# A graph attention layer: two steps gather from x, indices are loaded three steps ahead, ScalarE's order is changed

**Profiler page.** How to read it: one execution, slowest core, us unless ns; L and a number is a source line. 1 busy time by engine, 2 the same in 40 slices (tenths; PEclk the granted TensorE clock), 3 DMA queues, 4 the chain that set the end, 5 groups by cost and what they waited for, 6 DMA issues and landing times.

```text
span 3093.5 us, 45039 instructions
## 1 busy us (share of the span) xinstructions
PE 1598.4 (52%) x11357; PEld 1352.5 (44%) x11357; DVE 1263.0 (41%) x7377; ACT 1405.7 (45%) x3896; POOL 1583.9 (51%) x1674
## 2 busy tenths in 40 slices
PE   4255555555555555555555545555555555555455
PEld 3244444444444444444444444444444444444444
DVE  2244344444433444443344444344444334444444
ACT  2244444444444444444444444444444444444445
POOL 3545555555555555555555555555555555555551
PEclk6555555555555555555555555555555555555555
DMA  5112222222221222222122222222222222222220
GB/s 176 55 54 60 61 55 60 59 58 59 59 61 55 60 59 59 58 59 61 55 60 59 58 60 59 60 56 60 59 59 59 60 59 57 59 59 59 58 61 23
DMA packets 169471, 187.56 MB, mean 61 GB/s; under 512 B 126210, under 2 KB 126422, under 8 KB 169443
## 3 DMA queue, kind: packets, MB, share of 16 engines
q0 software_dynamic: 53280, 109.22, 12.3%
q1 hardware_dynamic: 115185, 77.11, 8.9%
q10 hardware_dynamic: 978, 0.91, 0.1%
HBM read 177.02 MB, written 10.07 MB: 60 GB/s over the span
## 4 chain that ended last, share of the span: by engine, by line
PE 38%; issue 37%; DVE 15%; ACT 6%; another core or an unknown queue 3%; DMA 1%; DVEq 0%; ACTq 0%; SPq 0%
PE ps_acc L905 24%; PE ps_hd L862 7%; ACT weight L726 5%; DVE hot L1106 4%; DVE ps_row L1149 3%; DVE edge L1128 2%; PE ps_row L874 2%; PE ps_acc L920 2%; DVE edge L1117 1%; PE ps_acc L904 1%; PE ps_spare L911 1%; DVE dst_rel L1080 1%; DVE edge_max L1159 1%; PE ps_misc L915 1%
## 5 line engine op out<-in xcount | busy, mean ns | idle before, releaser
L582 POOL DMA_INDIRECT got<-table,src_i x1665 | 1582.9, 951 | 1448.0 <-issue 1330.2
L905 PE MATMUL ps_acc<-got,weight 128*128 128x65 f32 x3330 | 794.0, 422 | 285.5 <-ACT weight L726 157.4
L905 PEld LDWEIGHTS ps_acc<-got,weight 128*128 128x128 f32 x3330 | 735.2, 329 | 359.4 <-DVE sums L1178 208.4
L862 PE MATMUL ps_hd<-h,hotT 128*128 128x64 bf16 x4995 | 389.9, 240 | 876.1 <-issue 843.0
L862 PEld LDWEIGHTS ps_hd<-h,hotT 128*128 128x128 bf16 x4995 | 337.6, 132 | 938.6 <-issue 889.7
L696 ACT ACTIVATE edge<-edge 128x256 f32<-128x256 f32 (+1 forms) x444 | 176.8, 398 | 1191.2 <-DVE edge L1117 1051.8
L726 ACT ACTIVATE weight<-hot,arg 128x128 f32<-128x128 bf16 x1665 | 506.3, 384 | 4.6 <-DVE arg L1165 4.6
L1149 DVE TENSOR_TENSOR_SCAN ps_row<-row_gap,row_max,ps_row 1x256 f32<-1x256 f32 x109 | 80.9, 743 | 721.5 <-PE ps_row L874 721.5
L1128 DVE CUSTOM_DVE_ANT_0 edge<-edge,ps_hd 128x64 f32<-128x64 f32 x1665 | 268.7, 215 | 138.6 <-ACT edge L696 76.3
L1212 DVE RECIPROCAL rstd<-std 128x1 f32<-128x1 f32 x111 | 18.1, 163 | 732.5 <-issue 575.8
L847 PE MATMUL ps_hot<-ident,hot 128*128 128x128 bf16 x1665 | 218.4, 309 | 157.4 <-DVE hot L1106 139.0
(11 more groups left out here) (117 smaller groups left out, 1360.4 us busy)
## 6 DMA issues: line engine op xcount, KB each, us to landing
edge<-in_edge_attr SPq DMA_DIRECT2D x111, 480.0 KB
got<-table,src_i POOLq DMA_INDIRECT x1665
table<-hx SPq DMA_DIRECT2D x12, 512.0 KB
hw<-table SPq DMA_DIRECT2D x111, 32.0 KB
xw<-in_x SPq DMA_DIRECT2D x111, 32.0 KB, 2.0
out<-y_out SPq DMA_DIRECT2D x111, 32.0 KB
x_piece<-in_x SPq DMA_DIRECT2D x3, 768.0 KB, 6.4
row_i<-in_dst SPq DMA_DIRECT2D x110, 1.0 KB
```

The lines of the kernel that those rows point to most:

```text
L582: pool.indirect_dma_start(got[b.four][:, g, 0:2 * D], None, table, bass.IndirectOffsetOnAxis(ap=src_i[b.four][:, g:g + 1], axis=0))\
L862: last = pe.matmul(expanded(g), hotT[b.two][:, g, :], h3[b.two][:, part, :], start=(part == 0), stop=(part == 2))
L905: last = pe.matmul(a_sum, weight[:, g, :], got[b.four][:, g, D:2 * D + 1], start=(g == 0), stop=(g == TILES - 1))
```

**Starting point.**

| | before |
|---|---|
| median of 3 runs | 3093.39 us (3090.44 to 3104.48) |
| profiled execution, its own time / span | 3095.28 / 3093.5 us |
| TensorE busy | 1598.4 us (52%) |
| VectorE busy | 1263.0 us (41%) |
| ScalarE busy | 1405.7 us (45%) |
| GpSimd busy | 1583.9 us (51%), 1,665 gathers |
| chain that ended last | PE 38%, issue 37%, DVE 15%, ACT 6% |
| TensorE's granted clock | 0.505 of full speed |

**Task.**

```
h      = x @ Watt.T + batt
e      = leaky_relu(sum(h[dst] * tanh(h[src] + edge_attr)) / 8)
alpha  = softmax of e over the edges of each target
neigh  = segment_sum(x[src] * alpha, dst)
y      = leaky_relu((x + neigh) @ W1.T + b1 + (x * neigh) @ W2.T + b2)
out    = layernorm(x + y)
```

**Patch.**

- The gathers of windows 0 and 1 take rows of x from the input, ahead of the table, and only the x half of their buffers is filled by them. Eight steps are added to the head, which transpose the gathered rows, project them and write h into the other half.
- SyncE loads indices three steps ahead (`far`) in place of two, ahead of the load of h; the load waits for the scores and ids of the window four earlier. The first three windows' indices are loaded by ScalarE's queue at the start.
- ScalarE does `set_ids` and the last tanh of a step ahead of `copy_sum_prod`, `copy_carry` and `deviation`; VectorE does `normalise_nodes` last in a step.
- In the final window VectorE forms the neighbours ahead of the bias of the window before, and `dense` waits for that bias.

```diff
     STEPS = [range(a, min(a + STEP, BLOCKS)) for a in range(0, BLOCKS, STEP)]
+    EARLY_STEPS = [(w, c) for w in range(2) for c in range(NC)]
+    HEAD_STEPS = len(STEPS) + len(EARLY_STEPS)
     CHECK_STEP, FALLS_STEP, BRANCH_STEP = 5, 9, 10
     PIECE = STEP * (len(STEPS) // PIECES)
-    TURNS = (FINAL - 2) // BUFS
+    TURNS = (FINAL - 3) // BUFS
...
+        def head_shape(s):
...
+            if s < len(STEPS):
+                return P, len(STEPS[s]) * D
+            return D, len(CHUNKS[EARLY_STEPS[s - len(STEPS)][1]]) * P
...
             def turn(t, k):
-                step(*(at_block(t, k + j) for j in (-3, -2, -1, 0, 1, 2)))
+                step(*(at_block(t, k + j) for j in (-3, -2, -1, 0, 1, 2, 3)))
...
+        def final(b):
+            return b.known and b.n == FINAL
...
-            def step(third, before, prev, b, nxt, ahead):
+            def step(third, before, prev, b, nxt, ahead, far):
                 stores_at = base_at(third) if exists(third) else None
...
                     load_nodes(b, nodes_at)
+                if exists(far) and follows(far, 3):
+                    if follows(far, BUFS):
...
+                        sp.wait_ge(consts, 5)
+                        sp.wait_ge(scored[NC - 1], far.n - (BUFS - 1))
+                        sp.wait_ge(ids_set, far.n - (BUFS - 1))
+                    load_indices(far)
                 if exists(ahead) and follows(ahead, 2):
...
                     sp.wait_ge(h_left_set, ahead.n - 1)
-                    load_indices(ahead)
                     load_h(ahead, h_at)
...
+            for b in (at_block(0, n) for n in range(2)):
+                pool.wait_ge(index_in[b.four], 32)
+                for c, tiles in enumerate(CHUNKS):
+                    for g in tiles:
+                        pool.indirect_dma_start(got[b.four][:, g, D:2 * D], None, x,
+                                                bass.IndirectOffsetOnAxis(ap=src_i[b.four][:, g:g + 1], axis=0))\
+                            .then_inc(gathered[b.four][c], 16)
             pool.wait_ge(consts, 5)
-            def gather(third, before, prev, b, nxt, ahead):
-                if not exists(b):
+            def gather(third, before, prev, b, nxt, ahead, far):
+                if not exists(b) or not follows(b, 2):
                     return
...
-            for n in range(2):
+            for n in range(3):
                 load_indices(at_block(0, n))
...
-                n = len(STEPS[s]) * D
+                p, n = head_shape(s)
                 act.wait_ge(xT_ps, s + 1)
...
                     act.wait_ge(h_ps, s - 1)
-                act.activation(xT[s % 2][:, 0:n], ps_hd[s % 2][:, 0:n], ACT.Copy).then_inc(xT_sb, 1)
+                act.activation(xT[s % 2][0:p, 0:n], ps_hd[s % 2][0:p, 0:n], ACT.Copy).then_inc(xT_sb, 1)
...
-            for s in range(len(STEPS)):
+            for s in range(HEAD_STEPS):
                 copy_xT(s)
...
-            def step(third, before, prev, b, nxt, ahead):
+            def step(third, before, prev, b, nxt, ahead, far):
                 if exists(b):
...
                     weigh(prev, 1)
+                if exists(b):
+                    set_ids(b)
+                    tanh(b, 3)
                 if exists(before):
...
                     deviation(third)
-                if exists(b):
-                    tanh(b, 3)
-                    set_ids(b)
...
+            def transpose_early(s):
+                w, c = EARLY_STEPS[s - len(STEPS)]
+                pe.wait_ge(gathered[w][c], 16 * len(CHUNKS[c]))
+                pe.wait_ge(xT_sb, s - 1)
+                for k, g in enumerate(CHUNKS[c]):
+                    last = pe.transpose(ps_hd[s % 2][0:D, k * P:(k + 1) * P], got[w][:, g, D:2 * D], ident[:, :])
+                last.then_inc(xT_ps, 1)
...
                     pe.wait_ge(h_sb, s - 1)
-                for k in range(0, len(STEPS[s]), 2):
-                    last = pe.matmul(ps_sc[s % 2][:, k * D:(k + 2) * D], xT[s % 2][:, k * D:(k + 2) * D],
-                                     watt2T[:, :], start=True, stop=True)
+                if s < len(STEPS):
+                    for k in range(0, len(STEPS[s]), 2):
+                        last = pe.matmul(ps_sc[s % 2][:, k * D:(k + 2) * D], xT[s % 2][:, k * D:(k + 2) * D],
+                                         watt2T[:, :], start=True, stop=True)
+                else:
+                    for k in range(len(CHUNKS[EARLY_STEPS[s - len(STEPS)][1]])):
+                        last = pe.matmul(ps_sc[s % 2][:, k * D:(k + 1) * D], xT[s % 2][0:D, k * P:(k + 1) * P],
+                                         watt2T[0:D, 0:D], start=True, stop=True)
                 last.then_inc(h_ps, 1)
-            for s in range(len(STEPS)):
-                transpose_x(s)
+            for s in range(HEAD_STEPS):
+                if s < len(STEPS):
+                    transpose_x(s)
+                else:
+                    transpose_early(s)
                 if s == 0:
...
                         .then_inc(head_ps, 1)
-            project(len(STEPS) - 1)
+            project(HEAD_STEPS - 1)
             pe.wait_ge(w12_in, 32)
...
                 pe.wait_ge(spT_sb, b.n + 1)
+                if final(b):
...
+                    pe.wait_ge(own["z1"], b.n)
                 pe.matmul(a_out, sum_prodT[:, :], w12T[:, :], start=True, stop=True).then_inc(out_ps, 1)
...
             pe.wait_ge(numbers_set, 1)
-            pe.wait_ge(h_sb, len(STEPS))
+            pe.wait_ge(h_sb, HEAD_STEPS)
             pe.transpose(row_iota, numbers, ident16[:, :]).then_inc(iota_ps, 1)
-            def step(third, before, prev, b, nxt, ahead):
+            def step(third, before, prev, b, nxt, ahead, far):
                 if exists(third):
...
+            def step_early(s):
...
+                w, c = EARLY_STEPS[s - len(STEPS)]
+                a, z = cols(c)
+                dve.wait_ge(h_ps, s + 1)
+                dve.tensor_tensor(got[w][:, a:z, 0:D], ps_sc[s % 2][:, 0:(z - a) * D].rearrange("p (b d) -> p b d", d=D),
+                                  batt_bc[:, :].rearrange("p (a d) -> p a d", a=1).to_broadcast([P, z - a, D]),
+                                  ALU.add).then_inc(h_sb, 1)
...
             dve.wait_ge(batt_in, 16)
-            for s in range(len(STEPS)):
-                step_h(s)
+            for s in range(HEAD_STEPS):
+                if s < len(STEPS):
+                    step_h(s)
+                else:
+                    step_early(s)
                 if s == CHECK_STEP:
...
             dve.wait_ge(iota_ps, 1)
-            dve.wait_ge(h_sb, len(STEPS))
+            dve.wait_ge(h_sb, HEAD_STEPS)
...
-            def step(third, before, prev, b, nxt, ahead):
+            def step(third, before, prev, b, nxt, ahead, far):
                 if exists(prev):
...
                     exponents(prev)
+                if final(before):
+                    dve.wait_ge(out_ps, third.n + 1)
+                    dve.wait_ge(xw_in[before.four], (before.fours + 1) * 16)
+                    neighbours(before, xw[before.four][:, :])
                 if exists(third):
...
                     dot(b, 1)
-                if exists(before):
+                if exists(before) and not final(before):
                     dve.wait_ge(xw_in[before.four], (before.fours + 1) * 16)
...
                     dot(b, 2)
-                if exists(third):
-                    normalise_nodes(third)
                 if exists(b):
...
                     set_gaps(b)
+                if exists(third):
+                    normalise_nodes(third)
```

**Outcome.** The edit cost 21.8% of the run time.

| | before | after |
|---|---|---|
| median of 10 runs each, same chip | 3090.32 us (3087.68 to 3104.77) | 3768.5 us (3766.03 to 3772.12) |
| ratio after / before, 95% interval | | 1.2185 [1.2167, 1.2203] |
| span of the profiled execution | 3093.5 us | 3768.0 us |
| TensorE / VectorE / ScalarE busy | 1598.4 / 1263.0 / 1405.7 us | 1626.6 / 1243.2 / 1375.5 us |
| GpSimd busy | 1583.9 us | 1578.4 us |

The account below looks back on a forecast made before the run. The prediction took the gathers, their drain and the wait to their next start to pace each step, near 27 us. It summed 3093 + 200 (steps) - 20 to near 3270 us, range 2990 to 3450.

Parts of the forecast that it names:

- the gathers pace the step: Steady step: 15 gathers take 18.7 us, about 21.5 us with drain, plus 5.3 us to the next start, near 27 us.
- the run of gathers in the head: Head of the kernel before: 40 gathers back to back end at 99.3 us, and ScalarE stands until 106.60.
- the single matmuls in the step looked at: Steady step, while gathers run: single expansion matmuls come 1.9 us or more apart, although their operands are there.
- the wait for indices would turn into a wait for the buffer: Before a step's gathers: they would wait for the first sums of the step before, 6.6 us behind the old start.
- a step would grow by some 2 us: Steady steps: 7 to 8 us from drain to next gathers in place of 5.3, or 200 us in 104 steps.
- engines starved of instructions: While gathers run: their transfers starve what feeds the other engines with instructions, so TensorE gets little done; no separate size.
- the head would gain 10 us or lose 20: Head: 30 gathers (38 us) leave the stretch but slow the table's building; 10 us gained to 20 lost.
- the end would gain 10 us: End of the kernel: one more step runs without gathers, 10 us gained.
- the order of ScalarE and VectorE was off the chain: Steady steps: the reordered ScalarE and VectorE work is off the chain of gathers and buffer wait; no size given.
- The strongest way to the other side: Steady steps: TensorE reaches the next sums while gathers run, the step keeps its length, about 3040 us; faster given 0.37.

**Why the prediction had the direction and missed the size.**

The main cause of the loss: with the indices there a step earlier, the gathers of a window start as soon as the first sums of the window four earlier have freed its buffer. That point lies 12.0 us behind the drain of the gathers before; the landing of the indices, on which they started until then, lies 5.0 us behind it. While gathers run and drain, some 21.5 us, the chain of a step stands still, so the later start lengthens each step from 27.1 to 33.4 us. The early load alone, put into the kernel before, took 3799.6 us where the kernel before took 3130.3; the changed kernel with the early load taken out took 3173.1.

- **That the gathers pace the step, and that they hold the other engines while they run.** Right for the steps. With 8 of 15 gathers the changed kernel took 2753.6 us in place of 3768.5, and in its last windows, without gathers, a step took 17.5 us and less. Two readings were rough: the run of gathers in the head has 45 gathers and not 40, and VectorE went on once in it, at 66.74 us, long before its end at 99.26; and the single matmuls in the step looked at came 1.4 to 2.8 us apart, not all 1.9 or more.
- **That the wait for indices would turn into a wait for the buffer.** Right: of 2101.9 us that GpSimd stood idle ahead of its gathers in the changed kernel, 1623.9 us were ended by TensorE's sums.
- **That a step would grow by some 2 us.** Here the prediction failed: it grew by 6.3 us. The prediction had read the buffer's wait about right, 6.6 us later than the old start of the gathers (measured: 12.0 - 5.0 = 7.0), and then given most of it back, because TensorE was thought to work ahead during the gathers, by about 55 matmuls, on the way to the next sums. TensorE did work ahead on record: in a steady step of the changed kernel, with gathers from 1502.15 to 1520.60 us, its row transposes stand at 1507.06. But VectorE's scan, which waits for them, started at 1523.69, when the gathers had drained. Work done ahead whose result doesn't arrive shortens nothing. So the whole way to the first sums, over the scan, the maxima and the weights, lay behind the drain: 12.0 us where 7 to 8 were foreseen. 105 steps of 6.3 us are 659 of the 674.5 us.
- **That the reason was engines starved of instructions.** The records speak against it. In that step of the changed kernel VectorE's 18.06 us ahead of the scan ended with a signal: in the trace's semaphore updates, TensorE's signal of the first expansion came at 1523.63 and that of the row transposes behind it at 1523.67, 0.04 us apart. In a step without gathers the two came 0.43 us apart (3713.79 and 3714.22), and the transposes alone take some 0.6 us on record. So in all likelihood both had been done long before, and their signals came late together. The Trainium skill, Perfetto Trace Analysis, "Summary: the profiler window per engine type", states that a matmul's end in the profile is estimated, and that a DMA whose descriptors GpSimd makes ends there with its descriptors, the movement of its data being hidden. The trace agrees: VectorE went on 16 us behind the recorded end of the transposes, and the 32 packets of the step's last gather moved after 1521 us, although its row had ended at 1520.60. In the kernel before it was the matmuls themselves that came late, one at a time, with the transposes behind the drain. The Trainium skill, Runtime: NRT & Kernel Launch, "Instruction fetch mechanics", states that each sequencer fetches its instructions over a DMA queue of its own while it executes, at a cost that is mostly hidden. The kernel before has 28 packets of instructions on record for its 111 steps, and none between 400 and 2900 us, while every step there stalls; as far as these records go, late fetches are not the reason. By which path the gathers hold matmuls and signals back stays open.
- **That the head would gain 10 us or lose 20.** Within its range: 2 us were lost by the sixth window's gathers. The gathers from x went out from 5.6 to 43.0 us, and the first gather from the table at 72.2 in place of 43.2 us.
- **That the end would gain 10 us.** It lost 13: from the last gather to the end it took 74.3 us in place of 60.9. One more window's first sums do fall behind the last gather, four in place of three, but the 105 steps from the sixth window's gathers to the last window's stayed as many as before.
- **That the order of ScalarE and VectorE was off the chain.** Its cost is small at most: with the indices two steps ahead and the rest of the change in place the kernel took 1.0138 of the kernel before, with an interval of [1.0115, 1.0161]. What makes these 1.4% is open; the early gathers from x may be part of it.
- **The strongest way to the other side**, that TensorE would reach the next sums while gathers run, failed at the same point: while gathers ran, no steady step's scan started.

That the start of the gathers decides, and not the early load, was shown by adding a wait. With indices three steps ahead and the gathers held until the exponents' arguments of the window three earlier were ready, 5.8 us behind the drain, the kernel took 3197.2 us and 28.0 us a step; held until the first weights, 8.3 us behind it, 3414.0 us and 30.0 us a step; held by the sums alone, 12.0 us, 3768.5 us and 33.4 us a step (this last on a chip that is 1.3% faster). The added wait puts a window's gathers off into the next step, where they start sooner behind the drain.

**What to carry to other kernels.**

An engine that waits may be keeping time for the others. Before a wait is taken away, find what the next wait of that engine will be and at which point of the step it ends; where that engine's work blocks the rest of the chain, a step lasts its work plus the time from its end to its next start. And an engine that is busy on record is no head start as long as those who wait for it don't move: look at the waiter's row, not at the worker's.

**What the hardware showed that had not been expected.**

- In the steps of the changed kernel TensorE's results reached VectorE up to 16 us behind the record of their matmuls while indirect gathers ran, and some 3 us after the last of 15 they came at once (VectorE's scan at 1523.69 us, the transposes that it waits for at 1507.06). In the kernel before, whose gathers start sooner behind the drain, the transposes themselves came late, at 1519.87 us, and the scan followed at 1520.53.
- The stall goes with the number of gathers, about 1.4 us for each: with 8 of the 15 the step fell from 33.4 to 23.8 us. An issue takes 1.25 us whether a row has 512 bytes (from the table) or 256 (from x), and both go with a stall: in the head of the changed kernel, VectorE stood idle for 19.6 us, until 48.06 us, with gathers from x running to 43.0.
- A wait added on GpSimd ahead of the gathers made the changed kernel faster by 571 us (3768.5 to 3197.2, on a chip that is 1.3% slower).
